# Score masks and feature evictions that take two PSUM banks in one instruction

### Which function is being tuned?

```python
h = _layernorm(x) * (1 + ca) + sa                       # sa, ca, ga, sb, cb, gb from silu(c) @ wmod
q, k, v = split(h @ qkv_w + qkv_b)                      # 16 heads of 8 channels
q_prime = relu(einsum('bhld,hdm->bhlm', q, proj))       # 64 features a head
k_prime = relu(einsum('bhld,hdm->bhlm', k, proj))
context = einsum('bhlm,bhlmd->bhld', q_prime, cumsum(k_prime * v, over l))
norm = einsum('bhlm,bhlm->bhl', q_prime, cumsum(k_prime, over l))
x = x + ga * ((context / (norm + 1e-6)) @ out_w + out_b)
h = _layernorm(x) * (1 + cb) + sb
e = argmax(h @ gate_w[e] + gate_b + expert_bias)
x = x + gb * (relu(h @ w1[e] + b1[e]) @ w2[e] + b2[e])
```

### Which lines change?

Each mask instruction takes two neighbouring banks of the ring, and so does each eviction of query features, transposed key features and natural keys. Each waits for the second of its banks, and raises its semaphore by two at its end. The tile's second mask joins the first, ahead of the short gating operations that stood between them; the value row stays ahead of the third and fourth. The eviction of hT comes behind both halves of the natural keys, where it stood between them.

```diff
--- before.py
+++ after.py
@@ -516,20 +516,21 @@
                     a.activation(parts[par][:, 1, :, :], split_r[:, :, :], ACT.Copy).then_inc(s["split_act"], 1)
                 base = 2 * (u + 1)
 
-                def natural_keys(h):
-
-                    act.wait_ge(s["kf_ready"], 2 * (n + 1) + h + 1)
-                    a.activation(kf[(u + 1) % 2][:, 512 * h:512 * h + 512], ring[:, (base + 8 + h) % 4, :],
-                                 ACT.Relu).then_inc(s["kf_done"], 1)
+                def two_banks(pos):
+                    return ring[:, (base + pos) % 4:(base + pos) % 4 + 2, :]
+
+                def natural_keys():
+
+                    act.wait_ge(s["kf_ready"], 2 * (n + 1) + 2)
+                    a.activation(kf[(u + 1) % 2][:, :].rearrange("p (b c) -> p b c", b=2), two_banks(8),
+                                 ACT.Relu).then_inc(s["kf_done"], 2)
                 if exists(1):
 
                     t, par = n + 1, (u + 1) % 2
                     wait(act, s["o_ready"], n)
-                    for h in range(2):
-                        act.wait_ge(s["q_ready"], 2 * t + h + 1)
-                        a.activation(qfT[par][:, 4 * h:4 * h + 4, :],
-                                     ring[:, (base + 4 + h) % 4, :].rearrange("p (j t) -> p j t", j=4),
-                                     ACT.Relu).then_inc(s["q_done"], 1)
+                    act.wait_ge(s["q_ready"], 2 * t + 2)
+                    a.activation(qfT[par][:, :, :].rearrange("p (b j) t -> p b (j t)", b=2), two_banks(4),
+                                 ACT.Relu).then_inc(s["q_done"], 2)
                 if exists(-1):
                     act.wait_ge(s["onT_ready"], n)
                     wait(act, s["proj_ready"], n - 1)
@@ -538,11 +539,9 @@
 
                     t = n + 1
                     wait(act, s["s_ready"], 4 * n + 4)
-                    for h in range(2):
-                        act.wait_ge(s["k_ready"], 2 * t + h + 1)
-                        a.activation(kfT[:, 4 * h:4 * h + 4, :],
-                                     ring[:, (base + 6 + h) % 4, :].rearrange("p (j t) -> p j t", j=4),
-                                     ACT.Relu).then_inc(s["k_done"], 1)
+                    act.wait_ge(s["k_ready"], 2 * t + 2)
+                    a.activation(kfT[:, :, :].rearrange("p (b j) t -> p b (j t)", b=2), two_banks(6),
+                                 ACT.Relu).then_inc(s["k_done"], 2)
                 if exists(-2):
                     act.wait_ge(s["h2T_ready"], n - 1)
                     wait(act, s["gate_ready"], n - 2)
@@ -566,7 +565,7 @@
                                      ACT.Copy).then_inc(s["state_done"], 1)
                 if exists(1):
                     wait(act, s["f_ready"], n)
-                    natural_keys(0)
+                    natural_keys()
                 if exists(3):
 
                     if isinstance(n, int) and n == FIRST:
@@ -578,8 +577,6 @@
                     settled(act)
                     a.activation(hT[:, :], m_ps[:, 0:P], ACT.Identity, scale=caT_g(grp(3)),
                                  bias=saT_g(grp(3))).then_inc(s["hT_done"], 1)
-                if exists(1):
-                    natural_keys(1)
 
             def caT_g(i):
                 return caT[:, :, :].rearrange("p b k -> p (b k)")[:, bass.ds(i, 1)]
@@ -638,10 +635,10 @@
 
                 def mask(k):
 
-                    dve.wait_ge(s["s_ready"], 4 * n + k + 1)
-                    v.tensor_tensor(scoresT[:, 4 * k:4 * k + 4, :],
-                                    ring[:, (base + k) % 4, :].rearrange("p (j t) -> p j t", j=4),
-                                    causal[:, None, :].to_broadcast([P, 4, P]), ALU.mult).then_inc(s["s_masked"], 1)
+                    dve.wait_ge(s["s_ready"], 4 * n + 2 * k + 2)
+                    v.tensor_tensor(scoresT[:, 8 * k:8 * k + 8, :],
+                                    ring[:, (base + 2 * k) % 4:(base + 2 * k) % 4 + 2, :].rearrange("p b (j t) -> p (b j) t", j=4),
+                                    causal[:, None, :].to_broadcast([P, 8, P]), ALU.mult).then_inc(s["s_masked"], 2)
 
 
                 if exists(-3):
@@ -668,8 +665,6 @@
                 if exists(-3):
                     dve.wait_ge(s["gate_steps"], 5 * (n - 3) + 4)
                     v.tensor_scalar(onehot[:, :], expert_rank[:, :], best[:, 0:1], None, ALU.is_equal).then_inc(s["gate_steps"], 1)
-                if exists(0):
-                    mask(1)
                 if exists(2):
 
                     t, k = n + 2, (u + 2) % 4
@@ -679,8 +674,7 @@
                                     m_ps[:, 2 * P:3 * P].rearrange("p (h d) -> p h d", h=HEADS),
                                     vb_row[:, :].rearrange("p (h d) -> p h d", h=HEADS), ALU.add).then_inc(s["v_done"], 1)
                 if exists(0):
-                    mask(2)
-                    mask(3)
+                    mask(1)
                 if exists(-1):
 
                     t = n - 1
```

### What did one profiled run look like?

One profiled execution on the slowest core, in us unless ns is written; L12 is line 12 of the kernel. 1 busy time (PEld: TensorE's weight loads), 2 busy tenths in 40 slices (PEclk: granted clock), 3 DMA queues, 4 the chain that ended last, 5 costly groups with the idle time before them and its releaser, 6 DMA issues.

```text
span 800.9 us, 34097 instructions
## 1 busy us (share of the span) xinstructions
PE 724.0 (90%) x10144; PEld 607.6 (76%) x10144; DVE 603.1 (75%) x2346; ACT 514.5 (64%) x1444; POOL 376.5 (47%) x681
## 2 busy tenths in 40 slices
PE   4989899999999999999999999999998459999993
PEld 1567677777777777777877777777886359999993
DVE  6747588877777777877777777877787658888883
ACT  2356576767767676676766776676774147777771
POOL 2113344544444444544445444544443317777785
PEclk9989999999999999999999999999999579999997
DMA  2256543333333343333433333333332155555440
GB/s 70 63 123 167 150 106 90 101 92 100 95 95 94 89 104 91 98 90 91 104 90 99 92 93 101 97 89 93 97 93 63 67 157 144 147 137 141 130 139 13
DMA packets 118838, 81.99 MB, mean 102 GB/s; under 512 B 15887, under 2 KB 113441, under 8 KB 118800
## 3 DMA queue, kind: packets, MB, share of 16 engines
q1 hardware_dynamic: 111840, 63.20, 32.1%
q0 software_dynamic: 6528, 17.72, 6.1%
q10 hardware_dynamic: 432, 0.61, 0.2%
HBM read 49.87 MB, written 32.15 MB: 102 GB/s over the span
## 4 chain that ended last, share of the span: by engine, by line
PE 85%; issue 5%; DVE 3%; DMA 3%; SPq 2%; POOL 1%; ACT 0%; POOLq 0%; DVEq 0%; ACTq 0%
PE ring L992 16%; PE m_ps L935 9%; PE ring L1140 8%; PE ring L1023 8%; PE o_ps L1075 7%; PE o_ps L1068 6%; PE f_ps L1045 4%; PE o_ps L1150 4%; PE f_ps L1150 4%; PE m_ps L1003 4%; PE ring L1105 3%; PE m_ps L1085 3%; PE m_ps L1005 2%; PE m_ps L1004 2%; PE f_ps L1123 2%
## 5 line engine op out<-in xcount | busy, mean ns | idle before, releaser
L642 DVE TENSOR_TENSOR scoresT<-ring,causal 128x512 f32<-128x512 f32 x256 | 168.9, 681 | 8.5 <-PE ring L992 7.9
L992 PE MATMUL ring<-qfT,kfT 64*128 64x128 f32 x2048 | 149.9, 286 | 3.8 <-issue 3.2
L437 POOL TENSOR_TENSOR h_tmp<-xn,mod_bc 128x128 f32<-128x128 f32 x64 | 29.1, 455 | 241.3 <-DVE xn L739 193.0
L992 PEld LDWEIGHTS ring<-qfT,kfT 64*128 64x128 f32 x2048 | 125.7, 188 | 14.0 <-issue 4.5
L1023 PE MATMUL ring<-stack,proj_st 96*128 96x128 bf16 x1024 | 80.9, 223 | 7.0 <-DMA stack<-parts_dram 7.0
L450 POOL DMA_INDIRECT dispatch<-stage,slot_i x64 | 65.8, 1028 | 37.3 <-POOL stage L440 34.3
L470 POOL DMA_INDIRECT out_x<-spare,res_i x72 | 71.7, 996 | 23.1 <-issue 20.0
L1075 PE MATMUL o_ps<-scoresT,vaug 128*32 128x128 f32 x2048 | 81.0, 277 | 0.0
L1023 PEld LDWEIGHTS ring<-stack,proj_st 96*128 96x128 bf16 x1024 | 61.5, 99 | 24.3 <-issue 8.8
L530 ACT ACTIVATE qfT<-ring 128x512 f32<-128x512 f32 x128 | 68.5, 586 | 14.9 <-PE ring L1023 14.9
L522 ACT ACTIVATE kf<-ring 128x512 f32<-128x512 f32 x128 | 76.3, 598 | 1.6
(11 more groups left out here) (200 smaller groups left out, 1845.6 us busy)
## 6 DMA issues: line engine op xcount, KB each, us to landing
parts_dram<-parts SPq DMA_DIRECT2D x192, 64.0 KB
stack<-parts_dram SPq DMA_DIRECT2D x64, 192.0 KB
stack<-parts_dram SPq DMA_DIRECT2D x64, 128.0 KB
xt<-dispatch SPq DMA_DIRECT2D x36, 200.0 KB, 2.5
qfT<-dispatch SPq DMA_DIRECT2D x36, 200.0 KB, 2.5
x_in<-in_L_attn_x SPq DMA_DIRECT2D x64, 64.0 KB, 1.8
stack<-parts_dram SPq DMA_DIRECT2D x64, 64.0 KB
w_sb<-in_L_ffn_w SPq DMA_DIRECT2D x16, 256.0 KB, 3.4
```

The source lines that it names most:

```text
L642: v.tensor_tensor(scoresT[:, 4 * k:4 * k + 4, :], ring[:, (base + k) % 4, :].rearrange("p (j t) -> p j t", j=4), causal[:, None, :].to_bro ...
L992: last = mm(ring[:, (base + 2 * G + h) % 4, P * (j % 4):P * (j % 4) + P], kfT[rows, j, :], qfT[u % 2][rows, j, :], start=True, stop=True, ...
```

### How long did it take before?

| | |
|---|---|
| time, median of 3 runs | 801.65 us (801.11 to 805.78) |
| the profiled execution's own time | 802.66 us |
| span of the profiled execution | 800.9 us |
| granted TensorE clock, mean | 0.969 of full speed |
| TensorE matmul busy | 724.0 us (90%) |
| VectorE busy | 603.1 us (75%), 2,346 instructions |
| ScalarE busy | 514.5 us (64%), 1,444 instructions |
| GpSimd busy | 376.5 us (47%) |
| chain that ended last, by engine | TensorE 85%, issue 5%, VectorE 3%, DMA 3% |
| score masks (L642), 128x512 | 256, 168.9 us, 681 ns each |
| qfT evictions (L530), 128x512 | 128, 68.5 us, 586 ns each |
| kfT evictions (L543), 128x512 | 128, 69.2 us, 598 ns each |
| kf evictions (L522), 128x512 | 128, 76.3 us, 598 ns each |

### What was expected?

TensorE was taken to set the pace, at some 9.1 us a tile. The later hT cost 64 x 0.76 x 0.25 = 12 us, less perhaps 1 us from shorter mask pairs, giving 812.5 us, range 799 to 826 us.

### What happened to the run time?

The edit cost 2.1% of the run time.

The kernel with the change takes 818.50 us (median of 4 runs, 816.88 to 822.94) against 802.37 us for the kernel before (4 runs, 801.11 to 805.78): a ratio of 1.0209, with a 95% interval of 1.0176 to 1.0242. It is slower by 16.1 us. The profiled execution took 816.88 us, with a span of 815.1 us.

The account below looks back on a forecast made before the run.

Parts of the forecast that it names:

- TensorE sets the pace, and shorter instructions elsewhere count only where it waits: TensorE's in-order program, some 9.1 us a tile, carries nearly all waits; VectorE and ScalarE savings count only where TensorE waits.
- hT comes 0.4 us later: On ScalarE, evicting hT behind both halves of the natural keys was estimated to put it 0.4 us later.
- In three tiles of four nearly all of the delay reaches TensorE, in the others about 0.1 us: At the qkv weight load, 34 of 45 tiles waited directly for hT and take the 0.4 us; others perhaps 0.1 us.
- Part is taken back at the wait for vaug: Behind the scores' second half, TensorE's wait absorbs 0.16 us, leaving some 0.25 us; in tiles waiting 0.53 us nothing stays.
- The shorter mask pairs give back 1 us: On VectorE, masks merged in pairs were to return perhaps 1 us over the whole kernel.
- The strongest way of not being slower: VectorE's own chain sets the vaug wait, which swallows hT's delay; merged masks save 0.1 us per tile; kernel ends at 796 us.
- The sum: Over 64 tiles, 64 x 0.76 x 0.25 = 12 us lost, less perhaps 1 us from mask pairs: 812.5 us.

### Why the kernel became slower, and where the prediction was off

**The main cause** is the place of one small eviction in ScalarE's queue. Before, hT (the input of the qkv matmuls) was evicted between the two halves of the natural keys; one instruction for both halves leaves no such place, and hT went behind it. It starts 0.93 us after the keys begin instead of 0.50 us after the first half, TensorE's weight load waits for it for 0.55 us per tile instead of 0.16 us, and a tile takes 9.34 us instead of 9.04 us. Moving hT behind both halves, with nothing merged, made the kernel 2.3% slower (821.11 against 803.06 us). Merging all that the change merges, with hT ahead of the natural keys, gave 801.64 us (ratio 0.9984, interval 0.9966 to 1.0002). So the order is both enough for the loss and needed for it.

**TensorE sets the pace, and shorter instructions elsewhere count only where it waits: held.** Everything merged but the natural keys gave a ratio of 1.0003 (0.9988 to 1.0017), though VectorE had 128 instructions fewer and ScalarE 128. The Trainium skill says as much in "Perfetto Trace Analysis", section "Optimizing Scalar/DVE Operations": grouping helps throughput if the engine is saturated, while "If Scalar/Vector aren't saturated, but are causing bubbles on other engines, breaking up instructions may allow work to be completed sooner." The trace agrees: ScalarE was busy for 64% and VectorE for 75% of the span, and putting the natural keys back into two instructions with hT between them recovered the whole loss. Here the place of the short instruction decided: the natural keys in one instruction, with hT ahead, were as fast. That TensorE sets the pace is true of the kernel before; with the change the chain that ended last lies on it for only 58% of the span.

**hT comes 0.4 us later: held**, at 0.43 us.

**In three tiles of four nearly all of the delay reaches TensorE, in the others about 0.1 us: held for the three.** The weight load's wait for hT went from 0.21 us to 0.63 us there. In the fourth tile it went from nothing to 0.27 us, more than the 0.1 us; the mean is 0.39 us more per tile.

**Part is taken back at the wait for vaug (the value row, for which TensorE waits after the second half of the scores), so that only 0.25 us stays in three tiles of four and nothing in the fourth: this is the step that failed.** The sum left 0.76 x 0.25 = 0.19 us per tile, and 0.30 us was measured. Two things were wrong with it.

First, the 0.25 us was read from a tile in which TensorE waited only 0.11 us for vaug, and 0.76 is the share of tiles that wait for hT. The short wait stands in one tile of four only. These are the first matmuls behind that wait in four tiles running, before the change (start and duration in us; in brackets the wait):

```profile
411.57 0.41 PE L935 MATMUL m_ps<-ident,o_sb 128*128 128x128 f32 x2 [0.53 <-issue]
420.56 0.41 PE L935 MATMUL m_ps<-ident,o_sb 128*128 128x128 f32 x2 [0.29 <-issue]
429.55 0.41 PE L935 MATMUL m_ps<-ident,o_sb 128*128 128x128 f32 x2 [0.36 <-issue]
438.30 0.41 PE L935 MATMUL m_ps<-ident,o_sb 128*128 128x128 f32 x2
```

If this wait swallowed the delay as was argued, next to nothing would have stayed in three tiles of four, and by this estimate 64 x 0.25 x 0.25 = 4 us would have been lost. So it is in part luck that the sum came as near as it did.

Second, the wait did shrink, from 12.7 us in 33 tiles to 2.9 us in 10 (matmuls, 200 to 600 us), but the delay was not gone with it. It went on past vaug, in a loop that the chain of the kernel after shows from one hT to the next, 9.32 us in all (start and duration in us):

```profile
399.88 0.36 ACT hT L578
...
401.22 1.14 PE ring L986 x16
...
402.45 0.06 DVE scoresT L639
...
404.08 0.30 DVE o_n L689
...
406.76 0.27 PE m_ps L929
...
407.05 0.04 ACT h2T L548
...
408.17 1.02 ACT kf L525
409.20 0.36 ACT hT L578
```

A later hT makes the second half of the scores (ring) later, then their masks (scoresT) and the normalised output o_n, which VectorE computes behind the masks. From 200 to 600 us TensorE's weight loads wait for o_n for 0.18 us per tile, a wait that was not there before. The matmuls behind that release ScalarE's eviction of h2T later, and in ScalarE's order the natural keys (kf) and the next hT stand behind it.

From one hT to the next the same four tiles took 9.47, 8.90, 8.99 and 8.85 us before and 9.42, 9.31, 9.32 and 9.32 us after: in three tiles of four 0.33 to 0.47 us stayed instead of 0.25 us, and in the fourth nothing, as was said. With hT moved behind both halves and nothing merged, the chain lies on TensorE for 61% of the span; with all pairs and hT ahead of the natural keys, for 80%. The pairs of masks add little to the wait for o_n: from 200 to 600 us it is 8.6 us in 33 tiles with only the natural keys merged, and 2.4 us in 12 tiles with everything else merged. The loop is read from the chain; no run took one of its links out by itself, apart from the place of hT.

**The shorter mask pairs give back 1 us: not seen.** With the masks and the other features in pairs and the natural keys apart, the interval of the ratio allows for 1.0 us less to 1.4 us more than before.

**The strongest way of not being slower, that the wait for vaug swallows the delay whole, did not happen:** in the profile that wait lost 0.23 us per tile while the wait for hT gained 0.39 us.

**The sum** gave 11 us more and 812.5 us; 16.1 us more and 818.50 us were measured, inside the range of 799 to 826 us. The 0.11 us per tile that the failed step left out are 7 us over 64 tiles, and the 1 us that the mask pairs did not give back comes on top. 64 tiles at 0.30 us would even be 19 us; the traces show where less was lost: hT's twentieth start lies only 3.1 us later than before (203.6 against 200.5 us), and from hT's last start to the first hidden-layer matmul of the expert stage the kernel took 48.9 us where it took 51.4 us before (614.6 to 663.5 against 598.2 to 649.6 us). In the slice from 600 to 700 us the granted clock was 0.88 against 0.85. Where those 2.5 us come from was not tried.

### What carries over to other kernels?

When two instructions are merged, look at what stood between them in the queue: the engine runs in order, and a short instruction that another engine waits for now stands behind the whole merged one. If the pair must be merged, put the short instruction ahead of it; here that alone took back the full loss (818.50 us with hT behind the pair, 801.64 us with it ahead). And fewer instructions on engines that were busy for 64% and 75% of the span brought nothing here, where a third engine set the pace. A wait further on that looks like slack need not swallow a delay: follow the delay through the other engines until it meets the same instruction of the next tile.

### What did the runs show of the hardware?

- Two neighbouring PSUM banks in one instruction cost no more than one bank twice. A mask of 1024 columns took 1219 ns where one of 512 took 681 ns, and the eviction of the natural keys 1024 ns against 598 ns. But back to back the two single evictions already overlapped, at 1.08 us for both, so that merging saved only 0.06 us, and for two masks 0.05 us (1.27 against 1.22 us).
- The Trainium skill, "VectorE: DVE Perf Modes", section on the TRN2 errata, puts a ScalarE instruction from PSUM to SBUF at 172 cycles and one per column at 1.2 GHz; from this I estimate 570 ns for 512 columns and 997 ns for 1024. The profile has 586 to 598 ns and 1011 to 1024 ns, 1 to 5% above, with the same step of some 426 ns between the two.
- An eviction placed earlier was worth nearly nothing here: with hT 0.5 us earlier than in the kernel before, nobody waited for it from 200 to 600 us, but a tile took 8.98 us ((598.1 - 202.9) / 44) instead of 9.04 us, as TensorE's wait for vaug grew from 12.7 us to 15.9 us.
